# A language-model tower on one core: where the weights are loaded, TensorE's gaps filled, attention one slot earlier

## The chip, the cores and the metric

The kernel runs on one core of one Trainium2 chip. The metric is the device time of one execution, in microseconds; lower is better. The core has five engines, each with its own instruction stream: TensorE (PE, matrix products and transposes into the memory PSUM), VectorE (DVE), ScalarE (ACT), GpSimd (POOL) and SyncE (SP, which here only issues DMAs). The streams meet only at semaphores. ScalarE and GpSimd can issue DMAs too.

## The reference, cut to what matters

```python
h = take(tok_w, x)                                  # x: 16 x 128 token ids, rows of 128 floats
n = layernorm(h)                                    # no gain, no bias
Q, K, V = n Wq^T, n Wk^T, n Wv^T                    # head width 64, 64 and 128
logits = -max(|Q|^2 + |K|^2 - 2 Q K^T, 0) / (2 lam^2)   # lam = max(exp(log_lambda), 0.001)
h = h + softmax(logits) V
n = layernorm(h)
leaf = product over 3 levels of sigmoid or 1 - sigmoid of (n rw^T + rb)   # 8 leaves, 7 nodes
y_e = gelu(n w1_e + b1_e) w2_e + b2_e               # 8 experts, 128 -> 512 -> 128
h = h + sum over e of leaf_e * y_e
```

Every batch row (128 tokens) attends within itself. All arithmetic is float32.

## The kernel before, in words

The 16 batch rows are worked in 4 groups of 4 (512 tokens). For a group the 8 experts are 16 half experts `u` (two 128-wide tiles of the hidden layer each). `up(g, u)` multiplies the normalized tokens by two tiles of w1 into the PSUM bank `hid[u % 2]`; ScalarE's `gelu(g, u)` turns that into `g_full`; then `g_full` is split into a rounded high part (`g_hi`) and a remainder (`g_lo`, `split` on VectorE), and `down(g, u)` multiplies both by w2. A full-precision product is three fast products: high by high, high by low, low by high, so up and down take 6 matmuls of 512 columns each. The high part is copied by ScalarE, or by VectorE for u = 1, 6, 9, 10 and 15 (`hi_on_act`).

The weights are split in the same way once, in 16 tiles `t` of 256 KB: tile 2e is w1 of expert e, tile 2e+1 its w2. A tile is loaded (`load_tile`), ScalarE copies its high part (`weights_high`), and VectorE (tiles 0 and 1) or GpSimd (the others) subtracts it from the raw one (`weights_low`). `up(0, u)` and `down(0, u)` wait for the low part of their tile (`weights_split`).

The work has a prologue and a loop. The prologue (lines 471 to 496 of ScalarE, 662 to 705 of VectorE, 880 to 909 of TensorE) does all of attention and the second norm for group 0, in two halves of two batch rows (`HALVES`, `first` and `second`), the first two ups, and the router. The loop runs over the groups and, within one, over 16 slots `s`. In slot s TensorE does `up(g, s+2)` and `down(g, s)`, ScalarE `gelu(g, s+2)`, VectorE `split(g, s+2)`, and between them stand the stages of attention of the next group at fixed slots: on TensorE in the kernel before `norm_turn(0)` at the end of slot 3, keys, queries and values at 4 and 5, `scores` at 6, `probs_turn` at 8, `attend` at 9, `norm_turn(1)` at 11, `router` at 12, `leaf_turn` at 14. VectorE's even slots open with `mix`, which weighs the two experts' sums with the leaves, and GpSimd's `add` sums them up.

The leaves of a group go through DRAM: TensorE turns them (`leaf_turn`), ScalarE copies them (`leaves_turned`), SyncE stores 16 KB and then reads them back to all 128 partitions in two transfers of 1 MB (`spread_leaves`). `mix(g, 0)` waits for the first of them. `norm_turn(0, c)` also waits for `leaf_t_ready` of the group, since both use bank pa[0].

Embedding rows come by indirect DMAs of GpSimd (`gather`, one per batch row). The ids arrive as 16 rows in a 32-row tile, VectorE clears the tile first and then transposes it. SyncE issues in this order: ids, the six small weight loads, tiles 2 to 7, the router's bias; it then waits for the gathers of group 0 and issues tiles 8 to 15. ScalarE issues tiles 0 and 1 ahead of all its work.

All this order is written out by hand: there is no scheduler.

Of the kernel before, what the change touches and what calls it, by code (L numbers as in the profile page):

```python
# [6 lines left out]
def bass_lm_tower_kernel(  # L7
# [21 lines left out]
    f32 = mybir.dt.float32  # L29
# [12 lines left out]
    GB = 4  # L42
# [19 lines left out]
    with ctx:  # L62
# [65 lines left out]
        ids_cleared = sem("ids_cleared")  # L128
# [156 lines left out]
        def _(sp):  # L285
            sp.wait_ge(ids_cleared, 1)
# [7 lines left out]
            for t in range(2, 8):  # L294
                load_tile(sp, t)
# [3 lines left out]
            for t in range(8, 2 * E):  # L299
                load_tile(sp, t)  # L300
# [27 lines left out]
        def _(pool):  # L328
# [11 lines left out]
            def gather_group(n):  # L340
                for b in range(n * GB, (n + 1) * GB):
                    gather(b, gathered_group[n - 1])

# [19 lines left out]
            pool.wait_ge(neg_half_set, 1)  # L363
            for c in HALVES:
# [12 lines left out]

            later_tiles = {2: (9,), 3: (10,), 4: (11,), 5: (12,), 6: (13,), 7: (14,), 8: (15,)}

            for g in range(G):  # L380
                n = g + 1
                for s in range(U):
                    if n < G and s == 1:
                        inverse_deviation(0, whole(n))
                    if n < G and s == 9:
# [5 lines left out]
                    if n + 1 < G and s == 11:  # L391
                        gather_group(n + 1)
# [4 lines left out]
        def _(act):  # L397
            act.dma_start(lam[:, 0:1], log_lambda.rearrange("(a n) -> a n", a=1).to_broadcast([P, 1])).then_inc(lambda_in, 16)
            for t in range(2):
                load_tile(act, t)  # L400
# [71 lines left out]
            weights_high(range(0, 7))  # L472
            turned(first)
            weights_high((7,))
# [506 lines left out]
```

## Time and profile before

| | us |
|---|---|
| median of 3 runs | 250.23 (249.48 to 250.87) |
| the profiled execution | 252.36 |
| its span in the trace | 250.6 |

| engine | busy us | share of the span |
|---|---|---|
| PE | 221.0 | 88% |
| DVE | 188.0 | 75% |
| ACT | 175.1 | 70% |
| POOL | 89.1 | 36% |

Times in the rows are from the start of the span, 1.8 us of the execution lie outside it. A matmul's busy time includes its drain, so back-to-back matmuls overlap in the rows; their spacing is read from the starts.

### The profile page before, as it was taken

Reading aid. Unit: us, or ns where it says so; the run is one execution under the profiler, and the core shown is the slowest. Engines: PE = TensorE matmul, PEld = TensorE weight load, DVE = VectorE, ACT = ScalarE, POOL = GpSimd, SP = SyncE. Lnnn points to the kernel's source line nnn. Section 1 sums busy time; section 2 is a strip of 40 time slices with the busy share of each in tenths; the row PEclk is TensorE's granted clock in tenths of the full one; section 3 lists DMA queues with packets and bytes.
Section 4 is the critical chain, followed back from the end, with each engine's and each line's share of the span. In section 5 each row is a group of like instructions: output and inputs, shape, how many; then the busy total and the mean of one; then the engine's idle time right before and its main releaser. Section 6 shows DMA issues by size and latency. Waiting matters only on the chain.

```text
span 250.6 us, 2964 instructions
## 1 busy us (share of the span) xinstructions
PE 221.0 (88%) x989; PEld 178.4 (71%) x989; DVE 188.0 (75%) x331; ACT 175.1 (70%) x263; POOL 89.1 (36%) x74
## 2 busy tenths in 40 slices
PE   0148699979999799999997999999998999999993
PEld 0036488858887588778885878778886888888881
DVE  2356716599989788788969789898598867778684
ACT  4434957857796638787787678877977487785850
POOL 2548272048653832312226832122223021222222
PEclk9999555999999799999999999999999999999999
DMA  5956010070000001710000107200000037000001
GB/s 120 281 140 197 1 31 13 24 315 0 3 0 0 21 21 63 290 30 0 1 4 0 31 10 279 103 0 0 0 4 0 0 106 277 0 0 0 3 0 42
DMA packets 10077, 15.11 MB, mean 60 GB/s; under 512 B 1167, under 2 KB 7758, under 8 KB 9038
## 3 DMA queue, kind: packets, MB, share of 16 engines
q1 hardware_dynamic: 8734, 13.34, 15.2%
q0 software_dynamic: 512, 1.05, 1.7%
q10 hardware_dynamic: 816, 0.52, 0.9%
q8 instruction: 8, 0.13, 0.2%
q14 instruction: 7, 0.06, 0.1%
HBM read 13.80 MB, written 1.11 MB: 60 GB/s over the span
## 4 chain that ended last, share of the span: by engine, by line
PE 57%; DVE 16%; issue 12%; POOL 6%; ACT 4%; DMA 4%; POOLq 0%
PE hid L843 8%; PE hid L839 8%; PE hid L840 8%; PE y L866 8%; PE y L867 8%; PE y L871 7%; DVE xn L560 4%; DVE g_lo L642 3%; DMA h<-in_L_tok_w_dram,ids_cols 2%; POOL acc L360 2%; POOL rstd_ffn L347 2%; ACT g_full L461 2%; DVE part L654 2%; PE pa L821 2%; PE pa L777 1%
## 5 line engine op out<-in xcount | busy, mean ns | idle before, releaser
L461 ACT ACTIVATE g_full<-hid,small_t 128x512 f32<-128x512 f32 x128 | 85.3, 687 | 33.2 <-PE hid L843 26.8
L642 DVE TENSOR_TENSOR g_lo<-g_full,g_hi 128x1024 fp32r<-128x1024 f32 x64 | 88.7, 1393 | 22.6 <-ACT g_hi L469 21.7
L360 POOL TENSOR_TENSOR acc<-acc,part 128x512 f32<-128x512 f32 x27 | 37.4, 1384 | 99.9 <-DVE part L654 99.9
L839 PE MATMUL hid<-x_hi,w_hi 128*128 128x512 f32 (+1 forms) x132 | 55.4, 419 | 1.0 <-ACT x_hi L445 1.0
L843 PE MATMUL hid<-x_lo,w_hi 128*128 128x512 f32 (+1 forms) x132 | 53.4, 404 | 0.4 <-DVE x_lo L613 0.4
L840 PE MATMUL hid<-x_hi,w_lo 128*128 128x512 f32 (+1 forms) x132 | 53.0, 402 | 0.0
L866 PE MATMUL y<-g_hi,w_hi 128*128 128x512 f32 x128 | 52.2, 408 | 0.0
L867 PE MATMUL y<-g_hi,w_lo 128*128 128x512 f32 x128 | 51.3, 401 | 0.0
L469 ACT ACTIVATE g_hi<-g_full 128x1024 fp32r<-128x1024 f32 x44 | 46.6, 1060 | 1.4
L871 PE MATMUL y<-g_lo,w_hi 128*128 128x512 f32 x128 | 40.1, 395 | 0.0
L839 PEld LDWEIGHTS hid<-x_hi,w_hi 128*128 128x128 f32 x132 | 26.3, 200 | 6.8 <-issue 0.9
L843 PEld LDWEIGHTS hid<-x_lo,w_hi 128*128 128x128 f32 x132 | 26.4, 200 | 6.0 <-DVE x_lo L613 0.7
L840 PEld LDWEIGHTS hid<-x_hi,w_lo 128*128 128x128 f32 x132 | 26.5, 201 | 4.5
L867 PEld LDWEIGHTS y<-g_hi,w_lo 128*128 128x128 f32 x128 | 24.7, 193 | 5.7
L866 PEld LDWEIGHTS y<-g_hi,w_hi 128*128 128x128 f32 x128 | 24.7, 193 | 5.5
L871 PEld LDWEIGHTS y<-g_lo,w_hi 128*128 128x128 f32 x128 | 24.2, 189 | 5.9
L336 POOL DMA_INDIRECT h<-in_L_tok_w_dram,ids_cols x16 | 19.3, 1207 | 8.6 <-DVE ids_cols L535 3.7
L353 POOL TENSOR_TENSOR w_lo<-w_raw,w_hi 128x512 fp32r<-128x512 f32 x14 | 20.1, 1463 | 0.7 <-DVE xn L560 0.7
L654 DVE SCALAR_TENSOR_TENSOR part<-y,small_t,leaf_bc 128x512 f32<-128x512 f32 x27 | 20.1, 744 | 0.1
L640 DVE CAST g_hi<-g_full 128x1024 fp32r<-128x1024 f32 x20 | 15.6, 780 | 4.6 <-ACT g_full L461 4.3
L777 PE MATMUL pa<-ident,xn 128*128 128x128 f32 x28 | 5.3, 308 | 13.9 <-DVE xn L560 13.9
L347 POOL TENSOR_TENSOR rstd_ffn<-veps_ffn,neg_half 128x4 f32<-128x4 f32 (+1 forms) x5 | 7.2, 1437 | 23.3 <-DVE veps_ffn L554 23.3
(116 smaller groups left out, 191.2 us busy)
## 6 DMA issues: line engine op xcount, KB each, us to landing
leaf_bc<-leaf_scratch SPq DMA_DIRECT2D x8, 1024.0 KB, 5.0
w_raw<-in_L_ffn_w_dram SPq DMA_DIRECT2D x14, 256.0 KB, 5.5
out_dram<-h SPq DMA_DIRECT2D x3, 256.0 KB, 2.2
w_raw<-in_L_ffn_w_dram ACTq DMA_DIRECT2D x2, 256.0 KB, 3.9
h<-in_L_tok_w_dram,ids_cols POOLq DMA_INDIRECT x16, 2.6
out_dram<-h SPq DMA_DIRECT2D x2, 128.0 KB, 1.9
wv_rows<-in_L_attn_Wv_dram SPq DMA_DIRECT2D x1, 64.0 KB
leaf_scratch<-leaf_t SPq DMA_DIRECT2D x4, 16.0 KB, 1.4
```

The lines of the kernel that those rows point to most:

```text
L353: nc.gpsimd.tensor_tensor(lo_tile(t), raw_tile(t), hi_tile(t).bitcast(f32), ALU.subtract).then_inc(w_lo_pool, 1)
L360: nc.gpsimd.tensor_tensor(acc[:, :], acc[:, :], part[:, e % 2, :], ALU.add).then_inc(added, 1)
L461: last = nc.scalar.activation(g_full[:, u % 2, t * N:(t + 1) * N], hid[u % 2][:, t * N:(t + 1) * N], ACT.Gelu, bias=b1_t(e, kp * UT + t))
L469: nc.scalar.activation(g_hi[:, u % HS, :], g_full[:, u % 2, :], ACT.Copy).then_inc(g_hi_act, 1)
L642: dve.tensor_tensor(g_lo[:, u % HS, :], g_full[:, u % 2, :], g_hi[:, u % HS, :].bitcast(f32), ALU.subtract).then_inc(g_lo_done, 1)
L654: dve.scalar_tensor_tensor(out=dst, in0=y[e % 2][:, :], scalar=b2_t(e), in1=leaf_bc[:, e, :], op0=ALU.add, op1=ALU.mult).then_inc(mixed, 1)
L839: mm(dst, w_hi, x_hi[:, toks], start=True, stop=False)
L840: mm(dst, w_lo, x_hi[:, toks], start=False, stop=False)
L843: return mm(dst, w_hi, x_lo[:, toks], start=False, stop=True)
L866: mm(dst, w2_hi[:, e, k, :], g_hi[:, u % HS, t * N:(t + 1) * N], start=k == 0, stop=False)
L867: mm(dst, w2_lo[:, e, k, :], g_hi[:, u % HS, t * N:(t + 1) * N], start=False, stop=False)
L871: last = mm(dst, w2_hi[:, e, k, :], g_lo[:, u % HS, t * N:(t + 1) * N], start=False, stop=k == KT - 1)
```

## The change

- The ids are loaded twice, into rows 0 to 15 by SyncE and 16 to 31 by ScalarE; the clearing and its semaphore go.
- Tiles 0 and 1 are issued by SyncE behind the small weights; tiles 2 to 15 behind the wait for the gathers of group 0. The gathers of group 1 move from the end of the prologue to between and behind the two `inverse_deviation(0)`; those of groups 2 and 3 from slot 11 to one in each of slots 12 to 15.
- The high and low parts of the weights move later, spread over the prologue and the loop of group 0.
- `fill(count)` issues that many transposes of the identity into an unused half of bank hid[1]; 47 of them stand in TensorE's prologue.
- The halves are ordered anew in the prologue: scores of the first ahead of the second's norm turn on TensorE, softmax of the first ahead of the second's keys on ScalarE, `probs_turned(second)` behind `normalize(1, first)` on VectorE. Gelu of half expert 0 goes ahead of `expert_input`, `router(0)` into slot 0, `router_tanh(0)` into slot 1 and the first leaves' copy into slot 2.
- In the loop the stages from the first norm to softmax and attend move up one slot; `normalize(1)` stays at slot 10. On TensorE `norm_turn(0)` goes from slot 3 to 2, keys, queries and values from 4 and 5 to 3 and 4, `scores` from 6 to 5, `probs_turn` from 8 to 7, `attend` from 9 to 8; on VectorE `moments(0)` from 1 to 0, `normalize(0)` from 2 to 1, `shifts` from 7 to 6, `probs_turned` from 8 to 7, `attend` and `moments(1)` from 9 to 8; on ScalarE `turned` from 4 to 3 and `softmax` from 7 to 6. The set of half experts whose high part VectorE copies stays. GpSimd waits for the first norm to be done before it goes on.

```diff
...
         def _(sp):
-            sp.wait_ge(ids_cleared, 1)
             sp.dma_start(ids_rows[0:NB, :], x).then_inc(ids_in, 16)
...
             sp.dma_start(small_rows[NODES + E:ROWS, :], b1_rows).then_inc(rows_in, 16)
-            for t in range(2, 8):
+            for t in range(2):
                 load_tile(sp, t)
...
                 sp.wait_ge(gathered_half[i], 16 * GB // 2)
-            for t in range(8, 2 * E):
+            for t in range(2, 2 * E):
                 load_tile(sp, t)
...
-            for c in HALVES:
-                inverse_deviation(0, c)
-
-            pool.wait_ge(ln_done[0], len(HALVES))
-            weights_low(range(DVE_TILES, 7))
-            for c in HALVES:
-                inverse_deviation(1, c)
+            inverse_deviation(0, first)
+            gather(GB, gathered_group[0])
+            inverse_deviation(0, second)
+            for b in range(GB + 1, 2 * GB):
+                gather(b, gathered_group[0])
+            weights_low((2,))
+            inverse_deviation(1, first)
+            weights_low((3,))
+            inverse_deviation(1, second)
             pool.wait_ge(ln_done[1], len(HALVES))
-            gather_group(1)
-            weights_low(range(7, 9))
-
-            later_tiles = {2: (9,), 3: (10,), 4: (11,), 5: (12,), 6: (13,), 7: (14,), 8: (15,)}
+            weights_low((4, 5))
+            later_tiles = {2: (6,), 3: (7, 8), 4: (9,), 5: (10,), 6: (11,), 7: (12,), 8: (13,), 11: (14,), 12: (15,)}
...
-                    if n < G and s == 1:
+                    if n < G and s == 0:
                         inverse_deviation(0, whole(n))
+                        pool.wait_ge(ln_done[0], last_turn(n))
...
-                    if n + 1 < G and s == 11:
-                        gather_group(n + 1)
+                    if n + 1 < G and s >= 12:
+                        gather((n + 1) * GB + s - 12, gathered_group[n])
...
         @block.scalar
         def _(act):
+            act.dma_start(ids_rows[NB:2 * NB, :], x).then_inc(ids_in, 16)
             act.dma_start(lam[:, 0:1], log_lambda.rearrange("(a n) -> a n", a=1).to_broadcast([P, 1])).then_inc(lambda_in, 16)
-            for t in range(2):
-                load_tile(act, t)
...
-            weights_high(range(0, 7))
+            weights_high(range(0, 2))
             turned(first)
-            weights_high((7,))
             keys(first)
...
-            keys(second)
             act.wait_ge(lam_step, 4)
             softmax(first)
+            keys(second)
             query_squares(*second.pairs[0])
             values(*second.pairs[0])
+            weights_high(range(2, 4))
             softmax(second)
             nc.scalar.activation(warm[:, :], lam[:, 1:2], ACT.Gelu)
-            weights_high(range(8, 11))
+            weights_high(range(4, 6))
             input_high(first)
-            weights_high(range(11, 14))
+            weights_high(range(6, 8))
             input_high(second)
+            weights_high((8,))
             act.wait_ge(small_ready, 1)
+            gelu(0, 0)
             for c in HALVES:
                 expert_input(c)
-            weights_high(range(14, 16))
-            gelu(0, 0)
-            router_tanh(0)
             gelu(0, 1)
+            later_tiles = {0: (9,), 1: (10,), 2: (11,), 4: (12, 13), 7: (14,), 8: (15,)}
...
-                    if c and s == 4:
+                    if c and s == 3:
                         turned(c)
...
+                    if g == 0 and s == 1:
+                        router_tanh(0)
...
-                    if g == 0 and s == 1:
+                    if g == 0 and s == 2:
                         leaves_turned(0)
...
-                    if c and s == 7:
+                    if c and s == 6:
                         softmax(c)
...
         @block.vector
         def _(dve):
-            dve.memset(ids_rows[:, :], 0).then_inc(ids_cleared, 1)
...
+            weights_low(0)
+            moments(0, first)
             dve.wait_ge(lam_exp, 1)
...
-            for t in range(DVE_TILES):
-                dve.wait_ge(w_hi_done, t + 1)
-                dve.tensor_tensor(lo_tile(t), raw_tile(t), hi_tile(t).bitcast(f32), ALU.subtract).then_inc(w_lo_dve, 1)
-            moments(0, first)
             normalize(0, first)
...
             moments(1, first)
+            weights_low(1)
+            normalize(1, first)
             probs_turned(second)
-            normalize(1, first)
             attend(second)
...
             input_low(second)
+            moments(0, whole(1))
+            split(0, 0)
             dve.wait_ge(bias_in, 16)
             router_bias(0)
             leaves(0)
-            split(0, 0)
             split(0, 1)
...
                         if s == 6:
-                            query_norms(*c.pairs[1])
+                            shifts(c)
                         if s == 7:
-                            shifts(c)
+                            probs_turned(c)
                         if s == 8:
-                            probs_turned(c)
-                        if s == 9:
                             attend(c)
                             moments(1, c)
...
+            def fill(count):
+                for i in range(count):
+                    turn(hid[1][:, N + i % 4 * P:N + i % 4 * P + P], ident[:, :], ident[:, :])
             first, second = HALVES
+            fill(18)
             norm_turn(0, first)
...
+            fill(4)
             keys_queries(first)
             values_queries(*first.pairs[0])
+            fill(1)
+            scores(first)
             norm_turn(0, second)
-            scores(first)
+            fill(4)
             keys_queries(second)
             values_queries(*second.pairs[0])
+            probs_turn(first)
+            fill(2)
             scores(second)
-            probs_turn(first)
             attend(first)
+            fill(8)
             probs_turn(second)
+            fill(4)
             attend(second)
+            fill(4)
             norm_turn(1, first)
+            fill(2)
...
+                    if g == 0 and s == 0:
+                        router(0)
                     if s + 2 < U:
                         up(g, s + 2)
...
-                        if s == 9:
+                        if s == 8:
                             attend(c)
...
-                    if g == 0 and s == 0:
+                    if g == 0 and s == 1:
                         leaf_turn(0)
...
-                        if s == 3:
+                        if s == 2:
                             norm_turn(0, c)
...
```

## Rows read from the trace of the kernel before

**Rows 1.** The page's table of 40 slices: granted clock and DMA share.
```profile
PEclk9999555999999799999999999999999999999999
DMA  5956010070000001710000107200000037000001
```
**Rows 2.** Busy time by stretch: stretch, its length, engines, PEclk, DMA share, GB/s.
```profile
16.60:28.40 11.80, 9.20 (x34) 7.48 (x34) 7.57 (x24) 7.49 (x19) 7.21 (x7) 0.89 0.48 145
28.40:38.60 10.20, 8.80 (x38) 7.73 (x37) 3.04 (x12) 6.64 (x13) 6.24 (x7) 0.50 0.10 26
...
53.80:83.10 29.30, 27.34 (x131) 22.23 (x131) 27.56 (x44) 22.61 (x34) 16.99 (x11) 1.00 0.04 15
83.10:88.10 5.00, 5.00 (x19) 4.04 (x19) 2.97 (x4) 3.03 (x4) 4.09 (x4) 0.66 0.11 31
```
**Rows 3.** GpSimd's timeline: start, duration, instruction, count, idle before and its releaser.
```profile
6.59 0.95 POOL L336 DMA_INDIRECT h<-in_L_tok_w_dram,ids_cols  x1 [0.30 <-issue]
...
95.74 1.30 POOL L360 TENSOR_TENSOR acc<-acc,part 128x512 f32<-128x512 f32 x1 [5.82 <-DVE part L654]
```
**Rows 4.** VectorE's timeline.
```profile
12.85 0.49 DVE L547 BATCH_NORM_STATS2 stats_attn<-h 128x6 f32<-128x128 f32 x2 [2.73 <-DMA h<-in_L_tok_w_dram,ids_cols]
...
50.65 3.06 DVE L560 TENSOR_SCALAR xn<-h,moment_attn,rstd_attn 128x128 f32<-128x128 f32 x4 [1.16 <-POOL rstd_attn L347]
53.63 0.74 DVE L654 SCALAR_TENSOR_TENSOR acc<-y,small_t,leaf_bc 128x512 f32<-128x512 f32 x1
...
135.49 2.08 DVE L560 TENSOR_SCALAR xn<-h,moment_ffn,rstd_ffn 128x128 f32<-128x128 f32 x4 [0.26 <-POOL rstd_ffn L347]
```
**Rows 5.** The gather's line, 0 to 20 us: time from issue to landing.
```profile
DMA to landing us min/median/max: 4.4/4.8/6.2
```
**Rows 6.** The same line, 25 to 60 us.
```profile
DMA to landing us min/median/max: 2.5/2.6/2.6
```
**Rows 7.** TensorE's timeline.
```profile
28.41 0.69 PE L777 MATMUL pa<-ident,xn 128*128 128x128 f32 x2
...
45.78 0.63 PE L871 MATMUL y<-g_lo,w_hi 128*128 128x512 f32 x2
...
53.76 0.66 PE L777 MATMUL pa<-ident,xn 128*128 128x128 f32 x4 [1.78 <-DVE xn L560]
...
83.06 0.66 PE L777 MATMUL pa<-ident,xn 128*128 128x128 f32 x4 [1.96 <-DVE xn L560]
...
137.63 0.66 PE L777 MATMUL pa<-ident,xn 128*128 128x128 f32 x4 [1.27 <-DVE xn L560]
```
**Rows 8.** The chain that ended last: start, its share of the chain, piece.
```profile
37.15 1.50 PE pa L821 x8
...
85.26 0.43 PE hid L840
...
88.06 0.79 PE pa L821 x8
...
103.97 0.23 PE hid L840
```
**Rows 9.** ScalarE's timeline.
```profile
33.75 0.38 ACT L445 ACTIVATE x_hi<-y 128x256 fp32r<-128x256 f32 x1 [2.68 <-PE y L777]
...
37.30 1.06 ACT L469 ACTIVATE g_hi<-g_full 128x1024 fp32r<-128x1024 f32 x1
...
46.74 0.25 ACT L453 ACTIVATE leaf_t<-pa 32x128 f32<-32x128 f32 x1
...
123.25 1.28 ACT L431 ACT_TABLE_LOAD   x1
```
**Rows 10.** SyncE's timeline of DMA issues.
```profile
48.44 0.80 SPq L310 DMA_DIRECT2D leaf_bc<-leaf_scratch  x2
...
97.91 3.07 SPq L310 DMA_DIRECT2D leaf_bc<-leaf_scratch  x2
```
**Rows 11.** The tile leaf_bc, 40 to 120 us: from issue to landing.
```profile
DMA to landing us min/median/max: 4.8/5.6/6.9
```

More of the change, by code:

```diff
@@ L338, in gather @@
                     in_offset=bass.IndirectOffsetOnAxis(ap=ids_cols[:, b:b + 1], axis=0)).then_inc(done, 16)
-            def gather_group(n):
-                for b in range(n * GB, (n + 1) * GB):
-                    gather(b, gathered_group[n - 1])
             def inverse_deviation(k, c):
@@ L363, in _ @@
             pool.wait_ge(neg_half_set, 1)
+            first, second = HALVES
             for c in HALVES:
@@ L512, in _ @@
                         gelu(n, s + 2 - U)
-                    if g == 0 and s == 1:
+                    if g == 0 and s == 2:
                         leaves_turned(0)
-                    if c and s == 4:
+                    if c and s == 3:
                         keys(c)
@@ L518, in _ @@
                         values(*c.pairs[0])
-                    if c and s == 5:
+                    if c and s == 4:
                         query_squares(*c.pairs[1])
                         values(*c.pairs[1])
-                    if c and s == 7:
+                    if c and s == 6:
                         softmax(c)
@@ L525, in _ @@
                         leaves_turned(n)
+                    if g == 0 and s in later_tiles:
+                        weights_high(later_tiles[s])
         @block.vector
         def _(dve):
-            dve.memset(ids_rows[:, :], 0).then_inc(ids_cleared, 1)
             dve.memset(q_side[0:HD, :], 0.25)
             dve.memset(v[:, :, D:D + 1], 1.0).then_inc(ones_set, 1)
-            dve.wait_ge(ids_in, 16)
+            dve.wait_ge(ids_in, 16 * 2)
             for j in range(S // 32):
@@ L660, in finish, with weights_low @@
                                   ALU.add).then_inc(out_ready, 1)
+            def weights_low(t):
+                dve.wait_ge(w_hi_done, t + 1)
+                dve.tensor_tensor(lo_tile(t), raw_tile(t), hi_tile(t).bitcast(f32), ALU.subtract).then_inc(w_lo_dve, 1)
             dve.wait_ge(rows_turned, 1)
@@ L666, in _ @@
             dve.tensor_copy(small_t[:, :], hid[1][:, 2 * P:2 * P + ROWS]).then_inc(small_ready, 1)
+            first, second = HALVES
+            weights_low(0)
+            moments(0, first)
             dve.wait_ge(lam_exp, 1)
@@ L675, in _ @@
             dve.tensor_scalar(lam[:, 4:5], lam[:, 5:6], -1.0, None, ALU.mult).then_inc(lam_step, 1)
-            for t in range(DVE_TILES):
-                dve.wait_ge(w_hi_done, t + 1)
-                dve.tensor_tensor(lo_tile(t), raw_tile(t), hi_tile(t).bitcast(f32), ALU.subtract).then_inc(w_lo_dve, 1)
-            first, second = HALVES
-            moments(0, first)
             normalize(0, first)
@@ L710, in _ @@
                     c = whole(n) if n < G else None
-                    if c and s == 2:
-                        normalize(0, c)
                     if s % 2 == 0 and s > 0:
@@ L741, in _ @@
                         finish(g - 1)
+                    if c and s == 0 and g > 0:
+                        moments(0, c)
                     if c and s == 1:
-                        moments(0, c)
+                        normalize(0, c)
             g, e = G - 1, E - 1
@@ L908, in _ @@
                     up_tile(u, t, tokens(second), second.turn if u == 0 and t == 0 else 0).then_inc(up_done, 1)
-            router(0)
             for g in range(G):
```

13 lines of the change are left out of this document (7 added, 6 removed).

## The prediction

> **What bounds the kernel now.** I read the page's 40 slices first, then a table by stretch, then each engine's timeline around the places where TensorE stands still. The loop is TensorE's: from 53.8 to 83.1 it is busy 27.3 of 29.3 us [rows 2], and no later stretch is looser. What a change can win lies in three places. One is the prologue, up to some 43 us. There the slices show a granted clock of about half, and a DMA system that is full in the second slice [rows 1]. The second is a set of waits of TensorE for the norms: 1.78 us at 53.76, 1.96 us at 83.06, 1.27 us at 137.63 [rows 7]; the next group repeats the last of these. The third is the clock again: after the wait at 83.06 it is granted at 0.66 on average over 5 us [rows 2]. The reader is also to see that VectorE is as full as TensorE between 53.8 and 83.1: 27.56 us busy of 29.3 [rows 2]. That decides a good part of what follows.
>
> **Loads behind the gathers.** The first half's statistics start at 12.85, released by a gather [rows 4]. The second gather was issued at 6.59 [rows 3], so it took 6.2 us, the longest of its line; the other gathers of the prologue took at least 4.4 [rows 5]. With the DMA engines empty the same instruction lands in 2.6 [rows 6]. Only tiles 0 and 1 and the small weights stay ahead of the gathers, 0.5 MB instead of 2 MB of tiles. The ids go out 0.3 us earlier, since the clearing is gone, so the second gather is issued at about 6.3 and lands at 8.9 if nothing is in its way, at 10.7 with the 4.4 us. I take 9.3: by my estimate tiles 0 and 1 are through a little after 7. VectorE's new `weights_low(0)` stands ahead of the statistics, but the tile is there by then. Gain at this point: 12.85 - 9.3 = 3.5 us, bounds 2.1 to 3.9.
>
> Beside the rows stands a rule of the Trainium skill, "DMA: Bandwidth & Descriptors", section on queues, rings and completion order: a DMA engine takes turns between the queues that have work, a packet at a time. By it a gather would hardly wait behind another queue's 2 MB, and this edit would be worth 0.3 us. Rows 5 against rows 6 speak against that, 4.4 to 6.2 us against 2.6, so I go by the rows here and keep the rule for the rival that it favours.
>
> **The fills, and the order in the prologue.** TensorE's speed by the chain: a 512-column matmul takes 0.43 us at 85.26 and 0.23 at 103.97, the router 1.50 at 37.15 and 0.79 at 88.06 [rows 8]: 1.2 and 2.4 GHz. The prologue goes at the slow pair (the granted clock is 0.50 from 28.4 to 38.6) [rows 2]. The slices before 25 us show full clock while TensorE stood idle, so what it really is there the rows leave open. I assume that 18 transposes in the one long gap, and fills in the others, bring the clock up before the first keys and hold it. The fills lie in gaps, except the four between `attend(second)` and `norm_turn(1, first)`, which cost their 0.4 us.
>
> Warm, the chain of the prologue is ScalarE's and VectorE's. I walked it with the durations of the timelines. From the first statistics to the first half's second norm turn it is 28.41 - 12.85 = 15.6 us now [rows 4, 7]; I get 15.2, the clock giving some 2 us and the new order taking most of that back (the second half's keys behind the first's softmax, `probs_turned(second)` behind a norm that shares GpSimd's port). So that turn is 3.9 us early. The 24 matmuls of 256 columns of the first two ups win nearly 0.1 us each; by the second half's `input_high`, at 33.75 now [rows 9], it is 5.1. Then `expert_input` waits behind `gelu(0, 0)` and its high copy of 1.06 us [rows 9], and the router with it; its own 0.7 us are won back. Slot 0 starts 4.8 us early.
>
> In slots 0 and 1 twelve matmuls at 0.23 instead of 0.43 are worth 2.4 us. Against it: `split(0, 1)` stands behind `leaves(0)`, which waits for a tanh that ScalarE now does after `gelu(0, 2)`, its high copy and one weight tile. TensorE waits about 2.2 us for it. So at the end of `down(0, 1)`, 46.4 now (start 45.78 and 0.63) [rows 7], the lead is about 5 us.
>
> **Where the lead goes.** The leaves of group 0 were copied at 46.74 [rows 9], their broadcast was issued at 48.44 [rows 10] and takes at least 4.8 us to land [rows 11]: 53.2, just ahead of `mix(0, 0)` at 53.63 [rows 4]. In the changed kernel `leaves_turned(0)` comes one gelu, one high copy and two weight tiles later in ScalarE's order. By my walk it is at 46.3, only 0.4 us early, and `mix(0, 0)` at 52.9, 0.7 early. Behind it VectorE has the same list of work as now up to `normalize(1)`, and it is full in that stretch. So the lead at `norm_turn(1)`, 83.06 now [rows 7], lies between 0.8 us (VectorE's list is what counts from `mix` on) and 3.2 us (TensorE's own lead after `down(0, 4)`, with the matmuls waiting for one late split). What speaks for more than the low end: the norm with its 3.06 us under GpSimd's subtraction [rows 4] is out of the way, since GpSimd now waits for it, and three subtractions of tiles 6 to 8 fall where VectorE waits anyhow. I take the middle, 2.0 us.
>
> **The dip of the clock.** After 83.06 about eight matmuls of 512 columns go at 0.43 instead of 0.23, 1.6 us. The wait that the dip followed is now broken into several shorter ones, so I count it as gone: -1.6, bounds 0 and -1.6.
>
> **Groups 1 and 2.** The move by a slot should remove the 1.27 us wait [rows 7], as the statistics come earlier. But the order within the slot has changed: the softmax, with a table load of 1.28 us on either side [rows 9], now follows `gelu(8)`, whose high part is ScalarE's (1.06 us), where it followed `gelu(9)`, whose high part is VectorE's. And VectorE now has `mix`, `attend`, `moments(1)` and a high copy of its own in one slot, where they were spread over two. Walked with the rows of group 1, `probs_turn` waits 0.7 us, `down(10)` 0.8 and `norm_turn(1)` 0.8 (the norm still takes 2.08 us beside GpSimd's add [rows 4]). Against the present waits each group loses about 0.9 us. Bounds: a win of 1.3 and a loss of 1.5. I take the walk's: +1.8 for two groups.
>
> **Gathers in slots 12 to 15.** The last two follow the add at 95.74 [rows 3], so the last is issued about 98.4 and lands at 101.0 by rows 6. The statistics, now in slot 0, want it at about 101.9. The slack is 0.9 us; the cover is that the transfer of 1 MB issued at 97.91 [rows 10] doesn't hold it up. I count 0; without the cover 0.9 to 2.7 us in each of two groups (4.4 and 6.2 [rows 5] less 2.6 and the slack). The rest (the second id load, `gelu(0, 0)` ahead, ScalarE's tiles in the loop) lies beside TensorE's work, and where not it is in the walk.
>
> **The sum.** -2.0 - 1.6 + 1.8 + 0 = -1.8 us. From the profiled execution, 252.4 us, that is 250.6; this execution lies 2.1 us above the median of the runs shown (250.23), so against the median 248.4 us.
>
> **The rivals.**
> - The whole lead is kept. The 5 us after `down(0, 1)` reach `norm_turn(1)` because VectorE, less disturbed, catches up. For it: VectorE's durations in group 0 are stretched by GpSimd in several places, as the 3.06 us for four norms [rows 4] show. Against it: the leaf broadcast. -5.0 - 1.6 + 1.8 = -4.8: 245.4 us; 243 if groups 1 and 2 win their wait too.
> - VectorE's list decides from the broadcast on: -0.8 - 1.6 + 1.8 = -0.6: 249.6 us. For it: 27.56 us busy of 29.3 [rows 2].
> - The slower side: the gathers behind the leaf broadcast. If the last gather takes over 3.5 us, TensorE's `norm_turn(0)` of slot 2 waits for it in groups 1 and 2. At the middle of 0.9 and 2.7, 1.8 us each: -1.8 + 3.6 = +1.8: 252.0 us. For it: rows 5. By the rule of the Trainium skill named above the gather would pass between the broadcast's packets, and this rival would fall; which is why I give it no more.
> - The fills don't bring the clock up: the chain of the prologue is slower by some 2 us and the fills stand in the way for 1 more. The lead at `norm_turn(1)` is gone: 0 - 1.6 + 1.8 = +0.2: 250.4 us. Against it: 18 transposes in a row; for it: the clock stayed at 0.50 from 28.4 to 38.6 although TensorE was busy 8.8 of 10.2 us [rows 2].
>
> **Chances.** My forecast 0.38, the kept lead 0.20, VectorE's list 0.17, the late gathers 0.17, cold fills 0.08. A measurement of this kernel tells about 0.5%, 1.25 us, from no change: faster is below 249.0, slower above 251.5. Faster: 0.34 of the forecast and 0.20 of the kept lead, 0.54. Slower: 0.15 of the late gathers, 0.07 from the tails of the cold fills and of VectorE's list, 0.22. Same: 0.24. The range for 8 in 10 goes from 243.5 (most of the kept lead) to 252.5 (the late gathers' middle and a little more); the forecast's own is 246.5 to 250.
>
> **What would show it.** First statistics near 9.3 and gathers of the prologue near 2.6 us. TensorE's matmuls of 256 columns at half the spacing, a granted clock of 1.00 from 16 to 43. The leaf copy near 46.3 and `mix(0, 0)` near 52.9, after a long idle of VectorE. `norm_turn(1)` of group 0 near 81 and no dip behind it. In group 1 waits of TensorE at `probs_turn`, `down(10)` and `norm_turn(1)`, 2.2 us in all. The gathers of slot 15 at 2.6 us. I am wrong if the leaves come much earlier than 46, if the waits of groups 1 and 2 vanish, or if the statistics of slot 0 wait for a DMA.

## The result

The changed kernel took 253.9 us median (252.4 to 255.1), the kernel before 250.6 in the same runs: a ratio of 1.0138 with a 95% interval of 1.0092 to 1.0183. It is slower, by 1.4%. The forecast was 248.4 us and faster.

Single executions of one kernel differ, and their mean granted clock with them. Of the 41 executions of the kernel before that stand beside the experiments, those at 0.981 or more took 249.2 to 250.1 us, those at 0.966 or less 250.7 to 252.9. The profile behind the rows of before is of one at 0.959 (252.4 us), 1.8 us above its median; that of the changed kernel is of one at 0.986 (254.4 us), 0.5 us above. The two profiles, read below, therefore account for 2.0 of the 3.4 us between the medians.

The page of the changed kernel, granted clock and DMA share by 40 slices (counted from 0) of a span of 252.6 us:

```profile
PEclk9998879999999999999999999999999999999999
DMA  2498000080000006400000008100000027000001
```

The long stretch at half clock in the prologue has shrunk to two drops (slices 3 to 5), and the dip at slice 13 is gone [rows 1]. The gathers come before the bulk of the tiles: the DMA engines fill only in slices 2 and 3.

VectorE's timeline of the changed kernel (start, duration, instruction, count, idle before and its releaser):

```profile
8.42 0.49 DVE L549 BATCH_NORM_STATS2 stats_attn<-h 128x6 f32<-128x128 f32 x2
...
22.11 1.55 DVE L562 TENSOR_SCALAR xn<-h,moment_ffn,rstd_ffn 128x128 f32<-128x128 f32 x2 [0.61 <-POOL rstd_ffn L341]
23.59 0.41 DVE L591 TENSOR_SCALAR prob_t<-y 128x256 f32<-128x256 f32 x1
...
34.99 0.19 DVE L621 TENSOR_TENSOR z<-pa,rb_bc 128x28 f32<-128x28 f32 x1 [0.77 <-PE pa L826]
40.13 0.18 DVE L626 TENSOR_SCALAR side<-th 128x28 f32<-128x28 f32 x1 [4.95 <-ACT th L447]
...
54.34 0.75 DVE L656 SCALAR_TENSOR_TENSOR acc<-y,small_t,leaf_bc 128x512 f32<-128x512 f32 x1 [6.92 <-DMA leaf_bc<-leaf_scratch]
...
99.05 2.11 DVE L644 TENSOR_TENSOR g_lo<-g_full,g_hi 128x1024 fp32r<-128x1024 f32 x1 [0.35 <-ACT g_hi L467]
101.19 0.87 DVE L549 BATCH_NORM_STATS2 stats_attn<-h 128x6 f32<-128x128 f32 x4
```

ScalarE's:

```profile
39.88 0.21 ACT L447 ACTIVATE th<-z 128x28 f32<-128x28 f32 x1
42.78 1.27 ACT L459 ACTIVATE g_full<-hid,small_t 128x512 f32<-128x512 f32 x2 [2.69 <-DVE g_lo L644]
...
47.81 0.25 ACT L451 ACTIVATE leaf_t<-pa 32x128 f32<-32x128 f32 x1
```

TensorE's:

```profile
11.85 0.70 PE L787 MATMUL pa<-xn_t,wkqv_t 128*128 128x256 f32 x2
...
24.05 1.23 PE L820 MATMUL y<-v,prob_t 128*128 128x129 f32 x4 [3.11 <-DVE prob_t L591]
25.93 0.64 PE L782 MATMUL pa<-ident,xn 128*128 128x128 f32 x2
...
33.56 1.32 PE L826 MATMUL pa<-small_t,x_t 128*128 128x7 f32 x8 [1.99 <-ACT x_t L437]
...
41.48 0.50 PE L871 MATMUL y<-g_hi,w_hi 128*128 128x512 f32 x1 [1.00 <-DVE g_hi L642]
...
48.20 0.63 PE L782 MATMUL pa<-ident,xn 128*128 128x128 f32 x4 [1.85 <-ACT leaf_t L451]
...
83.01 0.66 PE L782 MATMUL pa<-ident,xn 128*128 128x128 f32 x4 [1.25 <-DVE xn L562]
86.30 0.95 PE L826 MATMUL pa<-small_t,x_t 128*128 128x7 f32 x8
...
105.91 0.66 PE L782 MATMUL pa<-ident,xn 128*128 128x128 f32 x4 [1.32 <-DVE xn L562]
...
124.02 0.66 PE L813 MATMUL pa<-ident,prob 128*128 128x128 f32 x4 [0.49 <-ACT prob L429]
...
132.68 0.50 PE L871 MATMUL y<-g_hi,w_hi 128*128 128x512 f32 x1 [0.17 <-DVE g_hi L642]
...
137.74 0.66 PE L782 MATMUL pa<-ident,xn 128*128 128x128 f32 x4 [0.28 <-DVE xn L562]
```

The router of the next group in the kernel before:

```profile
87.90 0.95 PE L821 MATMUL pa<-small_t,x_t 128*128 128x7 f32 x8
```

Read from the front: the first statistics are 4.4 us early (12.85 before [rows 4]), the first half's second norm turn 2.5 (28.41 [rows 7]), the leaf copy 1.1 us late (46.74 [rows 9]) and the first mix 0.7 us late (53.63 [rows 4]). The norm turn of 83.06 is at 83.01: nothing of the lead is left. The router behind it is at 86.30, where it was at 87.90: the dip's 1.6 us are won. From there groups 1 and 2 take 54.7 and 54.8 us from router to router instead of 53.0 and 52.9, which is 3.6 us. 0 - 1.6 + 3.6 = +2.0 us, the difference of the spans (252.6 and 250.6).

So two questions were put to the chip. Where did the prologue's lead go, and what do the slots cost in groups 1 and 2?

### The profile page after: what moved, and what is told of

The parts are those of the page before. It is cut to its first block, busy times and chain, and to the rows that moved or that the text cites. A ratio compares the mean times of both kernels' runs of the same rounds, so it can differ in the third digit from the quotient of the medians.

```text
span 252.6 us, 3062 instructions
## 1 busy us (share of the span) xinstructions
PE 224.0 (89%) x1036; PEld 178.0 (70%) x1036; DVE 179.9 (71%) x330; ACT 173.2 (69%) x263; POOL 86.9 (34%) x74
## 4 chain that ended last, share of the span: by engine, by line
PE 41%; DVE 24%; ACT 13%; DMA 9%; issue 8%; POOL 5%; ACTq 0%; POOLq 0%; DVEq 0%
PE hid L844 6%; PE hid L848 6%; PE hid L845 6%; ACT g_full L459 5%; DMA h<-in_L_tok_w_dram,ids_cols 5%; PE y L871 5%; PE y L872 5%; PE y L876 5%; DVE xn L562 5%; DVE g_lo L644 4%; DVE part L656 3%; DVE g_hi L642 3%; POOL rstd_attn L341 2%; DMA leaf_bc<-leaf_scratch 2%; ACT g_hi L467 2%
## 5 line engine op out<-in xcount | busy, mean ns | idle before, releaser
L644 DVE TENSOR_TENSOR g_lo<-g_full,g_hi 128x1024 fp32r<-128x1024 f32 x64 | 83.8, 1320 | 29.8 <-ACT g_hi L467 29.1
L354 POOL TENSOR_TENSOR acc<-acc,part 128x512 f32<-128x512 f32 x27 | 35.4, 1313 | 121.7 <-DVE part L656 121.7
L844 PE MATMUL hid<-x_hi,w_hi 128*128 128x512 f32 (+1 forms) x132 | 54.1, 410 | 0.6 <-ACT x_hi L443 0.5
L848 PE MATMUL hid<-x_lo,w_hi 128*128 128x512 f32 (+1 forms) x132 | 51.8, 393 | 0.0
L845 PE MATMUL hid<-x_hi,w_lo 128*128 128x512 f32 (+1 forms) x132 | 51.5, 390 | 0.0
L848 PEld LDWEIGHTS hid<-x_lo,w_hi 128*128 128x128 f32 x132 | 25.1, 190 | 5.5 <-DVE x_lo L615 0.2
L845 PEld LDWEIGHTS hid<-x_hi,w_lo 128*128 128x128 f32 x132 | 25.3, 191 | 4.4
L347 POOL TENSOR_TENSOR w_lo<-w_raw,w_hi 128x512 fp32r<-128x512 f32 x14 | 21.3, 1533 | 17.2 <-DVE xn L562 15.7
L334 POOL DMA_INDIRECT h<-in_L_tok_w_dram,ids_cols x16 | 17.3, 1080 | 6.1 <-issue 3.3
L405 ACT ACTIVATE w_hi<-w_raw 128x512 fp32r<-128x512 f32 x16 | 9.6, 625 | 3.4 <-DMA w_raw<-in_L_ffn_w_dram 3.4
```

The lines of the kernel that those rows point to most:

```text
L354: nc.gpsimd.tensor_tensor(acc[:, :], acc[:, :], part[:, e % 2, :], ALU.add).then_inc(added, 1)
L644: dve.tensor_tensor(g_lo[:, u % HS, :], g_full[:, u % 2, :], g_hi[:, u % HS, :].bitcast(f32), ALU.subtract).then_inc(g_lo_done, 1)
L844: mm(dst, w_hi, x_hi[:, toks], start=True, stop=False)
L845: mm(dst, w_lo, x_hi[:, toks], start=False, stop=False)
L848: return mm(dst, w_hi, x_lo[:, toks], start=False, stop=True)
```

## The experiments

"Copy" is ScalarE's leaf copy of group 0; "periods" are the times between the stores of the leaves of two groups; all in us from one profiled execution each. The ratio is to the kernel before on the same chip, whose median was 251.1 to 251.4 beside the experiments. "Span less copy" is what the kernel needs from the copy to its end.

| kernel | median | ratio to before (95%) | copy | span | span less copy | periods |
|---|---|---|---|---|---|---|
| before | 250.6 | 1 | 46.74 | 250.6 | 203.9 | 49.5, 53.0, 52.9 |
| changed | 253.9 | 1.014 (1.009 to 1.018) | 47.81 | 252.6 | 204.8 | 46.8, 54.7, 54.8 |
| e1 gathers in slot 11 | 254.2 | 1.009 (1.006 to 1.013) | 47.77 | 252.7 | 204.9 | 48.3, 54.6, 53.6 |
| e4 old slots | 254.1 | 1.008 (1.005 to 1.012) | 48.23 | 253.3 | 205.1 | 50.2, 53.5, 53.0 |
| e3 leaves first | 248.0 | 0.985 (0.981 to 0.989) | 41.72 | 246.5 | 204.8 | 46.9, 54.7, 54.8 |
| b1 before, loads only | 254.5 | 1.011 (1.008 to 1.014) | 50.28 | 254.1 | 203.8 | 49.5, 52.9, 53.0 |
| e2 no fills | 260.1 | 1.031 (1.025 to 1.036) | 50.97 | 258.4 | 207.4 | 46.8, 57.4, 54.8 |
| e9 tanh first, copy late | 250.8 | 0.999 (0.995 to 1.002) | 44.67 | 249.4 | 204.7 | 46.9, 54.7, 54.8 |
| e10 leaves first, slot 11 | 250.0 | 0.995 (0.992 to 0.998) | 41.89 | 248.4 | 206.5 | 48.6, 54.6, 54.9 |
| e11 leaves first, mixed slots | 244.5 | 0.974 (0.971 to 0.977) | 41.58 | 242.6 | 201.0 | 46.9, 52.9, 52.9 |
| e13 tiles ahead | 259.0 | 1.032 (1.027 to 1.037) | 51.22 | 255.5 | 204.3 | 46.5, 54.6, 54.7 |
| e14 e11, probabilities first | 241.9 | 0.966 (0.961 to 0.971) | 38.86 | 239.9 | 201.0 | 46.8, 52.9, 52.9 |
| e15 e11, tile 14 early | 244.8 | 0.975 (0.971 to 0.979) | 41.68 | 242.9 | 201.2 | 47.0, 52.9, 52.9 |
| e16 both | 241.8 | 0.963 (0.959 to 0.967) | 38.88 | 240.0 | 201.1 | 47.0, 52.9, 52.9 |

**e1, gathers back in slot 11.**

```diff
-                    if n + 1 < G and s >= 12:
-                        gather((n + 1) * GB + s - 12, gathered_group[n])
+                    if n + 1 < G and s == 11:
+                        for b in range((n + 1) * GB, (n + 2) * GB):
+                            gather(b, gathered_group[n])
```

> The changed kernel with one part undone: the four gathers of a later group go back to slot 11. Theory A (the gathers of slots 12 to 15 land behind the leaf broadcast, 5.1 us instead of 2.5, and their statistics stand in slot 0): the statistics of groups 1 and 2 wait for no transfer, TensorE's waits of 1.6 and 1.7 us at the start of these groups go, and the time falls by some 2.6 us against the changed kernel: 251.3 us, 1.003 of before. Rival B (the softmax order one slot earlier is what costs): the waits at the start go but come back at the turns of the probabilities and at the second norm, and the time stays near 253.9 us, 1.014 of before.

No gain: the time is rival B's, the waits are neither theory's. In group 1 TensorE's norm turn still waits 1.16 us, though its gathers were issued by 87.3. Group 2 won 1.3 us and group 0 lost 1.5. VectorE's timeline of this kernel shows what took the 1.5, GpSimd's (second) what ran beside it:

```profile
88.22 3.03 DVE L627 TENSOR_SCALAR side<-th 128x28 f32<-128x28 f32 x1 [0.29 <-ACT th L448]
91.16 0.17 DVE L628 TENSOR_SCALAR side<-th 128x28 f32<-128x28 f32 x1
```

```profile
87.32 1.34 POOL L334 DMA_INDIRECT h<-in_L_tok_w_dram,ids_cols  x1 [0.31 <-issue]
88.69 1.30 POOL L354 TENSOR_TENSOR acc<-acc,part 128x512 f32<-128x512 f32 x1
89.93 1.26 POOL L347 TENSOR_TENSOR w_lo<-w_raw,w_hi 128x512 fp32r<-128x512 f32 x1
```

An operation on 28 columns took 3.03 us where its twin behind it took 0.17: it began beside a gather and ended with GpSimd's two tensor operations in a row. The Trainium skill ("GPSIMD Engine Reference", section "Specifications") says that GpSimd's SBUF interfaces are shared with VectorE, with contention for some of VectorE's forms; these rows agree, and here VectorE is held until both of GpSimd's tensor operations are over.

Groups 1 and 2 of this kernel differ in who starts first. VectorE's `g_lo` ahead of the statistics, then GpSimd's add beside it, in either group:

```profile
100.48 2.08 DVE L645 TENSOR_TENSOR g_lo<-g_full,g_hi 128x1024 fp32r<-128x1024 f32 x1 [0.38 <-ACT g_hi L468]
...
155.12 1.23 DVE L645 TENSOR_TENSOR g_lo<-g_full,g_hi 128x1024 fp32r<-128x1024 f32 x1
```

```profile
100.18 1.29 POOL L354 TENSOR_TENSOR acc<-acc,part 128x512 f32<-128x512 f32 x1 [3.92 <-DVE part L657]
...
155.12 2.38 POOL L354 TENSOR_TENSOR acc<-acc,part 128x512 f32<-128x512 f32 x1 [3.69 <-DVE part L657]
```

In group 1 the add starts 0.30 us ahead and VectorE's operation takes 2.08 us; in group 2 they start together and the add takes 2.38. The wait of 1.16 us goes with the first case.

**e4, the slots of before in the loop.** Each stage from `moments(0)` to `attend` one slot later again, on each engine, and the gathers back in slot 11 as in e1. One of the edits:

```diff
-                        if s == 2:
+                        if s == 3:
                             norm_turn(0, c)
```

> The changed kernel with the whole schedule of the loop's slots put back as it was (statistics in slot 1, norm in slot 2, keys to softmax in slots 4 to 9, gathers in slot 11); the new prologue stays. Theory A and rival B both give the periods of groups 1 and 2 back, 52.9 us instead of 54.7, so 3.6 us: 250.3 us, 0.999 of before. If this run and the one with the gathers alone put back come out equal, the gathers were all of it; theory A expects this one about 1 us faster, for the waits of 0.5 and 0.2 us in each group at the probabilities and the high copy. Rival C (the loss of groups 1 and 2 comes from elsewhere, such as the clock): 253 us or more.

The later groups came back (53.5 and 53.0), the time did not: group 0 took 50.2 instead of 46.8. The time is in the range of rival C, but not for its reason. TensorE's timeline and the stretch behind:

```profile
84.56 0.86 PE L783 MATMUL pa<-ident,xn 128*128 128x128 f32 x4 [3.20 <-DVE xn L563]
```

```profile
84.60:89.60 5.00, 5.00 (x19) 4.10 (x19) 2.83 (x3) 2.84 (x4) 4.08 (x4) 0.66 0.11 31
```

A wait of 3.20 us, and the dip of the clock to 0.66 is back as in [rows 2]. The edit thus lost some 3 us in group 0 and won 3 us in groups 1 and 2; both theories had missed the first half. Two limits: the profiled execution (255.1 us, clock 0.971) lies 1.1 us above the median, and two of the twelve, at a clock of 0.996, took 251.2 and 251.7 us, so the loss in group 0 isn't the same in all. And this run also puts the gathers back, which cost group 0 1.5 us in e1; what the slots alone are worth in group 0 isn't shown.

**e3, leaves first.** The places of before for the four steps to the leaves:

```diff
-            gelu(0, 0)
             for c in HALVES:
                 expert_input(c)
+            gelu(0, 0)
+            router_tanh(0)
             gelu(0, 1)
...
-                    if g == 0 and s == 1:
-                        router_tanh(0)
...
-                    if g == 0 and s == 2:
+                    if g == 0 and s == 1:
                         leaves_turned(0)
...
-                    if g == 0 and s == 1:
+                    if g == 0 and s == 0:
                         leaf_turn(0)
```

> The changed kernel, and for group 0 alone the way to the leaves is moved up on ScalarE and TensorE: the experts' input ahead of the first gelu, the tanh ahead of the second, the turn of the leaves in slot 0 and their copy in slot 1. Theory A (the leaves come late by order): the leaf store goes out 2 to 3 us earlier than 48.1, the first mix starts at 51.5 instead of 54.3, and TensorE's wait of 1.85 us at the first norm turn of slot 2 goes; 1 to 2.5 us of it reach the end: 252.2 us, 1.006 of before. Rival (VectorE's list is what sets the second norm of group 0 whatever the leaves do): the first mix is earlier and the time is unchanged, 253.9 us, 1.014.

A gain of 6 us, where the theories gave 1.7 and 0. ScalarE's timeline:

```profile
35.42 0.23 ACT L447 ACTIVATE th<-z 128x28 f32<-128x28 f32 x1 [1.39 <-DVE z L620]
35.55 2.41 ACT L459 ACTIVATE g_full<-hid,small_t 128x512 f32<-128x512 f32 x4
...
41.72 0.25 ACT L451 ACTIVATE leaf_t<-pa 32x128 f32<-32x128 f32 x1
```

The tanh is 4.5 us earlier, no gelu up to 60 us waits for a `g_lo`, and the copy is 6.1 us earlier. The span is 6.1 us shorter and all three periods are those of the changed kernel: the end follows the copy one to one.

**b1, the loads alone, on the kernel before.**

```diff
-            for t in range(2, 8):
-                load_tile(sp, t)
...
-            for t in range(8, 2 * E):
+            for t in range(2, 2 * E):
                 load_tile(sp, t)
```

> The kernel before with one part of the change: only tiles 0 and 1 are loaded ahead of the gathers, tiles 2 to 15 behind them. The first statistics come at 9 us instead of 12.85, and the whole prologue with the leaf copy by 3 to 4 us earlier. Theory A (in the kernel before all of the prologue's lead goes through the leaves and the broadcast to the first mix, so a lead that the leaves share reaches the end): 3 us faster, 247.5 us, 0.988 of before. Rival 1 (VectorE's list or the clock eats the lead in group 0): 250.5 us, 1.000. Rival 2 (tiles 2 to 7 now come too late for the weights' high and low parts): slower, 251.5 us or more.

Slower, as rival 2 had it, and more. The first statistics are at 10.0, 2.8 us early, but ScalarE's order has seven tiles ahead of the first keys:

```profile
14.72 0.63 ACT L405 ACTIVATE w_hi<-w_raw 128x512 fp32r<-128x512 f32 x1 [8.19 <-DMA w_raw<-in_L_ffn_w_dram]
...
17.71 0.63 ACT L405 ACTIVATE w_hi<-w_raw 128x512 fp32r<-128x512 f32 x1 [1.57 <-DMA w_raw<-in_L_ffn_w_dram]
...
21.50 0.38 ACT L414 ACTIVATE k_side<-pa 64x256 f32<-64x256 f32 x1 [0.79 <-PE pa L780]
```

The copy is 3.5 us late, and the span 3.5 us longer: the one-to-one rule holds for the kernel before too. By these rows the edit can pay only with the weights' high parts moved behind the norms; no run has these two alone.

**e2, no fills.**

```diff
-                for i in range(count):
+                for i in range(0):
```

> The changed kernel without the transposes of the identity: the fills issue nothing. Theory D (from the copy of group 0's leaves to the end the changed kernel needs 204.8 us, whatever lies before; in the prologue the fills bring TensorE to 2.4 GHz): without them the keys, values and norms of the prologue go at 1.2 GHz, the leaf copy is 1 to 3 us later than 47.8, and the time with it: 255 to 257 us, 1.017 or more. Rival (the clock falls at 24 and 34 us anyway, and the prologue's chain is ScalarE's and VectorE's): the leaf copy within 0.5 us of 47.8, no change, 1.012.

The copy is 3.2 us late, a little beyond theory D's 1 to 3. The fills did bring the clock up: without them the first keys take 1.19 us for the 0.70 at 11.85 above.

```profile
12.30 1.19 PE L787 MATMUL pa<-xn_t,wkqv_t 128*128 128x256 f32 x2 [0.56 <-ACT xn_t L409]
```

They don't do it in every execution. In three of the eleven profiles of kernels with the same 18 fills (e3, e10 and e13) the first keys still took 1.06 us.

The other 2.7 us of e2 lie in group 1, where the later timing let a late gather show. GpSimd's and VectorE's timelines:

```profile
99.21 0.94 POOL L334 DMA_INDIRECT h<-in_L_tok_w_dram,ids_cols  x1 [0.30 <-issue]
```

```profile
105.39 0.87 DVE L549 BATCH_NORM_STATS2 stats_attn<-h 128x6 f32<-128x128 f32 x4 [1.08 <-DMA h<-in_L_tok_w_dram,ids_cols]
```

The norm turn waited 2.4 us instead of 1.3, and from 112 to 124 us the clock was granted at 0.88.

**e9, tanh first, copy late.** e3 with `leaf_turn(0)` in slot 1 and `leaves_turned(0)` in slot 2.

```diff
-                    if g == 0 and s == 1:
+                    if g == 0 and s == 2:
                         leaves_turned(0)
...
-                    if g == 0 and s == 0:
+                    if g == 0 and s == 1:
                         leaf_turn(0)
```

> The kernel with the leaves first, but the turn of the leaves and their copy put back to slots 1 and 2, where the changed kernel has them; the experts' input and the tanh stay ahead of the gelus. Theory D (the end follows the leaf copy one to one): the leaf copy is at 44.4 instead of 41.7 and the time 2.7 us longer than with the leaves first, about 250.7 us, 0.997 of before. Rival (what the leaves first won is the stall behind the late tanh, 2.7 us of ScalarE and 1.0 of TensorE, and not the copy's time): as with the leaves first, 248.0 us, 0.985.

250.8 against 250.7 expected. Of the 6.1 us, 3.1 are the tanh's place (copy 47.81 to 44.67) and 3.0 the copy's own.

**e10, leaves first with the gathers in slot 11** (the diff of e1 on e3).

> The kernel with the leaves first, and the gathers of later groups back in slot 11. Theory A (late gathers cost 1.3 us in each of two groups): 245.4 us, 0.975 of before. Rival (with the gathers early, VectorE's last subtraction of slot 0 still takes 2.1 us beside GpSimd's add and ends as late as the gather did; a gain is a matter of which of the two engines starts first): group 1 unchanged at 54.6 us, the sum between 247 and 248.5 us, 0.983 to 0.989.

Slower than e3 by 1.9 us of span, and beyond the rival's 247 to 248.5 us. Groups 1 and 2 are as they were (54.6 and 54.9), so late gathers were not what made them longer. Nearly all of the 1.9 us is in group 0, where the same `side` takes 3.03 us again.

**e11, leaves first, mixed slots.** e3 with the slots of before in groups 1 and 2 alone, on all engines.

```diff
+                    o = 1 if g else 0
...
-                        if s == 2:
+                        if s == 2 + o:
                             norm_turn(0, c)
```

> The kernel with the leaves first, with the new slots in group 0 and the old ones in groups 1 and 2 (statistics in slot 1, keys in slot 4 to attend in slot 9); the gathers stay in slots 12 to 15. Theory E (the new slots win 2.7 to 3.4 us in group 0 and lose 1.2 to 1.9 us in each later group, where TensorE stops five times instead of once and each stop costs some 0.2 us beyond its gap): periods 46.9, 53.3 and 53.0 us instead of 46.9, 54.7 and 54.8, so 3.2 us faster than with the leaves first: 244.8 us, 0.974. Rival (a late gather, or the state in which group 0 hands over, costs the later groups, not their slots): 247.5 us or more, 0.984.

244.5 against 244.8 expected, and the periods are 46.9, 52.9, 52.9, with the gathers still in slots 12 to 15. The slots are what cost 1.8 and 1.9 us. The waits of one group explain most of it: 1.32, 0.49, 0.17 and 0.28 (the rows of 105.91 to 137.74) against one of 1.27 [rows 7] is 1.0 us. That the other 0.8 us are the drained pipeline at each stop is argued, not shown. Nor was the kernel run with the old slots in group 0 too and the gathers late, so that the new slots pay there is not shown by a run of its own.

**e13, tiles ahead.**

```diff
-            for t in range(2):
+            for t in range(8):
                 load_tile(sp, t)
...
-            for t in range(2, 2 * E):
+            for t in range(8, 2 * E):
                 load_tile(sp, t)
```

> The changed kernel with tiles 0 to 7 loaded ahead of the wait for the gathers, 2 MB of tiles as in the kernel before, all from SP's queue. Theory F (a gather waits behind the bulk loads that were issued before it): the first statistics come at 12 to 13 us instead of 8.4, the leaf copy moves by as much, and the time is 3 to 4 us longer than the changed kernel's: 257.5 us, 1.025 of before. Rival (the gathers pass between the packets of the loads, and the first statistics came earlier only because the ids did): first statistics within 0.5 us of 8.4 and no change, 253.9 us, 1.012.

Slower, as theory F had it, and the rival falls. VectorE's timeline, and the line of the gathers up to 9 us, of this kernel and then of the changed one:

```profile
10.58 0.49 DVE L549 BATCH_NORM_STATS2 stats_attn<-h 128x6 f32<-128x128 f32 x2 [2.38 <-DMA h<-in_L_tok_w_dram,ids_cols]
```

```profile
DMA to landing us min/median/max: 3.5/5.4/6.6
```

```profile
DMA to landing us min/median/max: 2.5/3.1/3.4
```

The gathers, issued at the same times (the first at 3.77 and 3.79), take up to 6.6 us instead of 3.4. The statistics are 2.2 us late, less than the some 4 expected, the copy 3.4 us; the first keys went slow here (1.06 us). By the ratios (1.032 against 1.014) the time is about 4.5 us longer; the profile is of its fastest execution, 257.3 us, so where the others lost more isn't shown.

With 2 MB of tiles ahead, the statistics of this kernel are still 2.3 us earlier than in the kernel before (12.85). So the tiles behind the gathers win 2.2 us of the 4.4 by this run, 2.8 by b1. Of the rest 1.3 us are the ids: in the changed kernel they land 1.6 to 1.9 us after their issue where they took 3.0, and the first gather is issued at 3.79 where it was at 5.13.

The Trainium skill's rule of turns between queues ("DMA: Bandwidth & Descriptors", section "Queues, rings and completion order") would have let them pass between the packets; the measurement decides, and says they are held up.

**e14 to e16, on e11.** First, the second half's turned probabilities ahead of the first half's norm:

```diff
-            normalize(1, first)
             probs_turned(second)
+            normalize(1, first)
```

> The kernel with the leaves first and mixed slots, and VectorE copies the second half's turned probabilities ahead of the first half's second norm, which takes 1.55 us beside GpSimd's subtraction. TensorE's idle of 3.1 us ahead of attend(second) shrinks to about 1 us. If the clock's drop at 24 us follows that idle, the granted clock stays at 1.00 from 24 to 30 us, the leaf copy comes 1 to 2 us earlier than 41.6 and the time is 243 us, 0.968 of before. Rival (the first half's norm, now later, decides; the drop has another cause): leaf copy within 0.5 us of 41.6, 244.5 us, 0.974.

TensorE's timeline and two stretches of this kernel, then the stretch behind the old idle in e11:

```profile
21.89 0.71 PE L823 MATMUL y<-v,prob_t 128*128 128x129 f32 x4 [0.94 <-DVE prob_t L591]
```

```profile
21.80:24.90 3.10, 1.97 (x13) 1.53 (x14) 2.75 (x8) 1.47 (x4) 1.53 (x2) 1.00 0.64 191
24.90:38.00 13.10, 11.84 (x64) 9.46 (x64) 8.24 (x26) 9.76 (x19) 4.22 (x4) 1.00 0.01 1
```

```profile
24.00:27.10 3.10, 2.93 (x12) 2.53 (x12) 1.64 (x9) 0.44 (x2) 0.00 (x0) 0.50 0.01 3
```

The idle of 3.11 us is 0.94, the clock stays at 1.00, the copy is 2.7 us earlier and the span 2.7 us shorter: 241.9 us against 243 expected. Then tile 14:

```diff
-            later_tiles = {2: (6,), 3: (7, 8), 4: (9,), 5: (10,), 6: (11,), 7: (12,), 8: (13,), 11: (14,), 12: (15,)}
+            later_tiles = {2: (6,), 3: (7, 8), 4: (9,), 5: (10,), 6: (11,), 7: (12,), 8: (13,), 9: (14,), 12: (15,)}
```

> The kernel with the leaves first and mixed slots, and GpSimd's low part of tile 14 two slots earlier (slot 9, behind the second deviation) instead of in slot 11 right behind an add. Theory G (a VectorE instruction that starts beside two GpSimd tensor operations in a row is held until both are over, as the norm of four batches, 3.06 us at 73.73): the norm takes 2.1 us or less, TensorE's wait of 1.3 us at the second norm turn of group 0 goes, and the time is 1.0 to 1.3 us shorter: 243.3 us, 0.969. Rival (VectorE's work ahead of it decides): 244.5 us, 0.974.

> Both of the last two edits on the kernel with the leaves first and mixed slots. If each wins what its theory gives and they don't meet, the sum: 241.5 to 242.5 us, 0.963 of before. Rival (the earlier prologue is lost again at the first mix or at the norms of group 0): 243.5 us or more.

VectorE's timeline of e11, then of e15:

```profile
70.79 2.36 DVE L644 TENSOR_TENSOR g_lo<-g_full,g_hi 128x1024 fp32r<-128x1024 f32 x2
73.07 0.74 DVE L656 SCALAR_TENSOR_TENSOR part<-y,small_t,leaf_bc 128x512 f32<-128x512 f32 x1
73.73 3.06 DVE L562 TENSOR_SCALAR xn<-h,moment_ffn,rstd_ffn 128x128 f32<-128x128 f32 x4
```

```profile
70.92 3.46 DVE L644 TENSOR_TENSOR g_lo<-g_full,g_hi 128x1024 fp32r<-128x1024 f32 x2
74.30 0.74 DVE L656 SCALAR_TENSOR_TENSOR part<-y,small_t,leaf_bc 128x512 f32<-128x512 f32 x1
74.97 2.06 DVE L562 TENSOR_SCALAR xn<-h,moment_ffn,rstd_ffn 128x128 f32<-128x128 f32 x4
```

The norm shrank from 3.06 to 2.06 us as theory G had it, but the subtraction now meets a pair of `g_lo`, 3.46 us instead of 2.36, and TensorE waits 1.35 us where it waited 1.27. The stall was moved, not removed: e15 took 244.8 us and not 243.3, and both edits together 241.8 against 241.9 us. e11 and all that is built on it beat both kernels, e14 and e16 by 3.4 and 3.7% of before.

## Why the prediction was wrong

In the spans the sum was -1.8 us and came out at +2.0. Of the 3.8 us between them, 2.0 are the term "where the lead goes" and 1.8 the term "groups 1 and 2". Both terms had a mechanism in part wrong, not a size alone.

- **Loads behind the gathers:** the direction was right; the first statistics came at 8.4, not 9.3, since the second gather was issued at 5.25 and not 6.3: the ids, taken as 0.3 us early, were 1.3 us early. The gain of 4.4 us lies outside the bounds of 2.1 to 3.9.
- **Prologue:** the second norm turn of the first half was 2.5 us early, not 3.9, the second half's `input_high` 4.5, not 5.1. The clock was not 1.00 throughout: it is granted at 0.50 from 24.0 to 27.1, behind the idle of 3.11 us, and again from 34.6 to 37.3, after the 1.99. The norm stretched beside GpSimd stood in my list; that TensorE's wait for what stood behind it would cost the clock did not.
- **The step that failed first: the late tanh.** I saw `split(0, 1)` behind `leaves(0)` and charged 2.2 us to TensorE, which waited 1.00. It also holds ScalarE (2.69 us for a `g_lo`), which owns the copy; e9 gives the tanh's place alone as 3.1 us of the copy. The copy was at 47.8 instead of 46.3, and `mix(0, 0)` at 54.3 instead of 52.9.
- **The lead, -2.0:** it was 0. From copy to norm turn the changed kernel takes 35.2 us and the one before 36.3, so the list behind the copy did win 1.1 us, just what the copy had lost. I had bounded this term by 0.8 from below, and that bound rested on a first mix 0.7 us early; it was 0.7 late.
- **The dip, -1.6:** right for the profiled execution (router 4.8 us behind the norm turn before, 3.3 now). But the sum then took off 2.1 us more, because that execution lies above the median, and it was one with a low clock. If that excess is in part the dip itself, the median had less to win, and the two steps count it twice. No profile of a faster execution is there to show it.
- **Groups 1 and 2, +1.8:** right in sign, 3.6 in size. The three waits were smaller than walked (0.49, 0.17, 0.28 against 0.7, 0.8, 0.8). I had not seen the fourth, 1.32 us at `norm_turn(0)`: the `g_lo` ahead of the statistics takes 2.11 us beside GpSimd's add.
- **Gathers, 0:** the slowest took 5.1 us, not 2.6, so the assumed cover (that the broadcast doesn't hold them up) was wrong; [rows 5] had pointed that way. Yet they cost nothing here: the statistics follow the 2.11 us `g_lo` at 101.19. The rival of late gathers came near (+1.8 by its sum, +2.0 in the spans) with the wrong cause; by e10 and e11 it falls. That they cost nothing was luck, with little room: in e2 the same gather took 6.2 us and held VectorE for 1.08, with a clock of 0.88 behind it.
- **Cold fills:** the fills did bring the clock up in most executions, though not in all. The rival put a cold chain at 2 us; without the fills the copy was 3.2 us later.

What stays open: why GpSimd's add starts ahead of VectorE in group 1 of e1 and beside it in group 2, why the fills bring the clock up in some executions only, and what TensorE loses at each stop beyond its gap.

## What to carry over

Find the one short operation through which each stage passes (here a 0.25 us copy ahead of a broadcast that all the mixing waits for) and follow a change to it before anything else; a lead that does not reach it is not a lead. When an operation is moved behind others on its engine, charge its wait to every engine that waits for what is queued behind it, round the whole ring of buffers. And a schedule shift can act differently in the first group than in the steady ones: measure them apart.

## What the runs showed of the hardware

- A VectorE operation of 0.17 us took 3.03 us beside a gather and two GpSimd tensor operations in a row (e1), a norm of 1.1 us took 3.06 beside two (e11). Where the two engines started together, GpSimd's add took 2.38 us instead of 1.29 (e1).
- A gather issued beside 2 MB of loads landed after 3.5 to 6.6 us, one beside the 1 MB broadcast after up to 5.1 (6.2 in e2), alone after 2.5.
- The granted clock fell to 0.50 behind an idle of TensorE of 3.11 us (e11), and stayed at 1.00 when the idle was 0.94 (e14).
- After the same 18 fills the first keys took 0.70 us in eight profiles and 1.06 in three; without fills 1.19.
